# A graph network on one core: the first edge stage's gathers issued from the start, into a ring of 26 batches, and its pipeline reordered

## The chip, the cores and the metric

The kernel runs on one core of a Trainium2 chip. The time is the device time of the whole program in microseconds. Five engines each run their own instruction stream, in order: TensorE (PE) for matmuls and transposes, VectorE (DVE), ScalarE (ACT), GpSimd (POOL), and SyncE (SP), which here only issues DMAs. They wait for each other on semaphores.

## The reference

Two graph layers over 12,500 nodes and 212,500 edges, sorted by destination, with 128 features.

```python
edge_index = jnp.stack([src, dst])
h = jnp.maximum(_layernorm(x, axis=-1), 0.0)
# L0: msg = relu(h[src] + edge_attr); aggr = segment_sum(msg, dst)
#     z = (1 + eps) * h + aggr;  relu(z @ W1 + b1) @ W2 + b2
x = x + _L0_gnn_ref(h, edge_index, edge_attr_128, ...)
h = jnp.maximum(_layernorm(x, axis=-1), 0.0)
# L1: bf = exp(-128 * (dist - mu)**2)
#     bf = ssp(bf @ W1 + b1); bf = ssp(bf @ W2 + b2)       (ssp = softplus - log 2)
#     msg = h[src] * edge_feat * bf * cutoff(dist); node_h = segment_prod(msg, dst)
#     ssp(node_h @ W3 + b3)
x = x + _L1_gnn_ref(h, edge_attr_128, edge_weight, src, dst, ...)
```

## The kernel before, in words

Nodes are padded to 25 groups of 512 (NG = 25, B = 512), edges to 416 batches of 512 (NB = 416, T = 4 tiles of 128). Five stages follow each other:

- **norm**: each node group's rows are loaded by SP, their moments taken on the vector engine (`moments`, L642 to L667) with the reciprocal root refined in small `newton` steps, normed and rectified on ScalarE (`norm`, L384), written to `h0` in DRAM, and transposed into the accumulator `acc` (L673). Then constants are prepared and the edge batches sorted into ones whose destinations fit one window of 128 nodes and others (L685 to L707: a per-edge test on 128x1664 tables, a sum over partitions on TensorE, a reduction at L701).
- **edge stage 1**: for each batch GpSimd gathers 512 rows of `h0` by four indirect DMAs (L330), SP loads the edges, the vector engine adds both (L745), ScalarE rectifies (L412), TensorE sums the messages by a one-hot matrix into a window of `acc` (L550; the vector engine adds it, L755). In the same steps the filter of stage 2 is computed from the distances: Gaussian basis on ScalarE, first layer (L530), exp (ScalarE), cap (vector engine, L737), log (ScalarE), `ssp1` (L772), second layer (L536), the same again up to `ssp2` (L768), and a product with the transposed edges (L777), written to DRAM. One cap and one log serve the first layer of one batch and the second of another, side by side in a 1024-wide pair.
- **node MLP**: two layers over the accumulator (L562, L567), x1 = x + MLP (L793; x loaded from and x1 written to DRAM), a second layer norm, and `h1` written to DRAM.
- **edge stage 2**: again 1664 gathers, from `h1` (the same helper, L330), products and a segmented scan.
- **last**: product with W3, softplus, and the addition of x1, read back from DRAM, on GpSimd (L360).

The order on each engine is written out by hand: `pipeline` (L60 to L71) calls a step function with a step number, and each step does several batches' pieces at fixed lags; there is no planner. On GpSimd, gathers go into four buffers, so batch b waits for the add of batch b-4:

```python
            pool.wait_ge(a_norm, NG)
            for k in range(2):
                pool.wait_ge(h0_out[k], landed(NG, k, 2))
            pool.wait_ge(src_in, 16)
            for b in range(NB):
                wait(pool, added, b - 3)
                gather(b, h0_dram, g0_in)
```

The constants (five of them 0.85 MB tables by edge) are issued by GpSimd ahead of that (L334, L336). The SP queue carries all loads and stores of rows, edges, filters, `h1` and x1 in program order.

Of the kernel before, what the change touches and what calls it, by code (L numbers as in the profile page):

```python
# [7 lines left out]
F32 = mybir.dt.float32  # L24
BF16 = mybir.dt.bfloat16
# [5 lines left out]
P = 128  # L31
T = 4
B = P * T
UNROLL = 4
LN2 = float(np.log(2.0))
LN_EPS = 1e-5
EXP_CAP = 2.0 ** 60
Z_CAP = 40.0
GAMMA = 128.0
ONSET, CUTOFF = 0.8, 1.0  # L40
# [19 lines left out]
def pipeline(engine, n, tail, step):  # L60


    head, whole = 2 * UNROLL, n - n % UNROLL
    for s in range(min(head, whole)):
        step(s, s % UNROLL)
    if head < whole:
        with engine.Fori(head // UNROLL, whole // UNROLL) as turn:
            for u in range(UNROLL):
                step(turn * UNROLL + u, u)
    for s in range(whole, n + tail):  # L70
        step(s, s % UNROLL)  # L71


def program(nc, x_rows, x_cols, src_t, dst_t, prev_t, next_t, dst_rows, base, dist_t, dist_rows,
# [7 lines left out]
    assert NB % UNROLL == 0 and CH <= B  # L82
# [3 lines left out]
    x1_dram = nc.dram_tensor("x1_cols", (NG, P, B), F32, kind="Internal").ap()  # L86
    filt_dram = nc.dram_tensor("filtered_edges", (NB, P, B), F32, kind="Internal").ap()

    with ExitStack() as ctx:
# [6 lines left out]
        def sems(name, n):  # L96
            return [sem(f"{name}{i}") for i in range(n)]

# [18 lines left out]

        place = sb("place", [P, NB, T])
        end_place = sb("end_place", [P, NB, T])
        cut_start = sb("cut_start", [P, NC])  # L120
        cut_rest = sb("cut_rest", [P, NC])
        code = sb("code", [1, NB], I32)

# [4 lines left out]
        ga = [sb(f"gathered{i}", [P, B]) for i in range(4)]  # L128
        eb = [sb(f"edges{i}", [P, B]) for i in range(4)]
        mb = [sb(f"message{i}", [P, B]) for i in range(2)]  # L130
        hot = [sb(f"hot{i}", [P, B]) for i in range(2)]
        spread = [sb(f"spread{i}", [P, B]) for i in range(4)]
        bf = [sb(f"basis{i}", [P, B]) for i in range(2)]

        pair = [sb(f"logs{i}", [P, 2 * B]) for i in range(2)]
        y1, y2 = [t[:, 0:B] for t in pair], [t[:, B:2 * B] for t in pair]
        a1 = [sb(f"hidden{i}", [P, B]) for i in range(2)]
        fo = [sb(f"filtered{i}", [P, B]) for i in range(2)]

        rest_rows, start_rows = mb, [sb(f"start_rows{i}", [P, B]) for i in range(2)]  # L140
        rest = bf + y1
        by_node = y1 + y2
        scan, scan_rows = fo, [sb(f"scan_rows{i}", [P, B]) for i in range(2)]
        src_i = sb("src_i", [P, NC], I32)
# [7 lines left out]


        dst_i = sb("dst_i", [P, NC], I32)
        prev_i = sb("prev_i", [P, NC], I32)
        next_i = sb("next_i", [P, NC], I32)
        dist_e = sb("dist_e", [P, NC])
        base_i = sb("base_i", [P, NB], I32)
        good = sb("good", [P, NB])
# [13 lines left out]
        cuts_ready = sem("cuts_ready")  # L173


        xa_in, xb_in, xc_in = sems("xa_in", 4), sems("xb_in", 4), sems("xc_in", 4)
# [5 lines left out]
        c_z, c_cap, c_exp, c_log, c_ssp, c_sum = (sem("c_" + n) for n in (  # L182
            "z", "cap", "exp", "log", "ssp", "sum"))
        h0_out, h1_out = (sems(n, 2) for n in ("h0_out", "h1_out"))
        x1_out, out_out = (sems(n, 4) for n in ("x1_out", "out_out"))
# [5 lines left out]
        e_in = sems("e_in", 4)  # L191
        dist_in, g0_in, filt_out = sems("dist_in", 4), sems("g0_in", 4), sems("filt_out", 2)
        added, hot0, relu0, turned0, win0, acc0 = (sem(n) for n in (
            "added", "hot0", "relu0", "turned0", "win0", "acc0"))
        squared, basis = sem("squared"), sem("basis")
# [15 lines left out]
            (dist_e[:], dist_t), (iota[:], iota_in), (neg_mu[:], mu),  # L211
            (w01[:], W01), (w02[:], W02), (w11[:], W11), (w12[:], W12), (w13[:], W13),
            (c01[:], b01), (c02[:], b02), (c11[:], b11), (c12[:], b12), (c13[:], b13),
            (dst_i[:], dst_t), (prev_i[:], prev_t), (next_i[:], next_t),
            (base_i[:], base),
        ]
        FIRST, CONSTS = 16 * len(first_consts), 16 * len(consts)
# [11 lines left out]
        def in_edge_order(tile):  # L229

            return tile[:].rearrange("f (p t) -> f t p", t=T)
# [4 lines left out]
        def logs(s, lag, k):  # L236


            first = 0 if live(s, lag, NB) else B
            last = 2 * B if live(s, lag + 2, NB) else B  # L240
            return pair[k][:, first:last]

        @block.sync
        def _(sp):
            def norm_x(s, u):
                if isinstance(s, int) and s == 1:
                    for tile, dram in first_consts:
                        sp.dma_start(tile, dram).then_inc(first_in, 16)
                if live(s, 0, NG):
                    wait(sp, a_norm, s - 3)  # L250
                    sp.dma_start(ga[u][:], x_rows[bass.ds(s, 1)].rearrange("a p c -> (a p) c")).then_inc(xa_in[u], 16)
                if live(s, 3, NG):
                    j, k = s - 3, (u - 3) % 2
                    wait(sp, a_norm, j + 1)
                    sp.dma_start(h0_dram[bass.ds(j * B, B), :].rearrange("(p t) f -> p (t f)", t=T),
                                 mb[k][:]).then_inc(h0_out[k], 16)

            pipeline(sp, NG, 3, norm_x)

            def edges_0(s, u):  # L260
                if live(s, 1, NB):
                    b, r = s - 1, (u - 1) % 4
                    wait(sp, squared, b - 3)
                    sp.dma_start(spread[r][:], dist_rows[bass.ds(b, 1)].rearrange("a c -> (a c)").partition_broadcast(P)).then_inc(dist_in[r], 16)
                if live(s, 2, NB):
                    b, r = s - 2, (u - 2) % 4
                    wait(sp, added, b - 3)
                    wait(sp, e_turned, b - 3)
                    sp.dma_start(eb[r][:], edge[bass.ds(b, 1)].rearrange("a p c -> (a p) c")).then_inc(e_in[r], 16)
                if live(s, 6, NB):  # L270
                    b, k = s - 6, u % 2
                    wait(sp, filtered, b + 1)
                    sp.dma_start(filt_dram[bass.ds(b, 1)].rearrange("a p c -> (a p) c"), fo[k][:]).then_inc(filt_out[k], 16)

            pipeline(sp, NB, 6, edges_0)

            def mlp_0(s, u):
                if live(s, 0, NG):
                    wait(sp, b_x1, s - 3)
                    sp.dma_start(eb[u][:], x_cols[bass.ds(s, 1)].rearrange("a p c -> (a p) c")).then_inc(xb_in[u], 16)  # L280
                if live(s, 4, NG):
                    j = s - 4
                    wait(sp, b_x1, j + 1)
                    sp.dma_start(x1_dram[bass.ds(j, 1)].rearrange("a p c -> (a p) c"), by_node[u][:]).then_inc(x1_out[u], 16)
                if live(s, 7, NG):
                    j, k = s - 7, (u - 7) % 2
                    wait(sp, b_norm, j + 1)
                    sp.dma_start(h1_dram[bass.ds(j * B, B), :].rearrange("(p t) f -> p (t f)", t=T),
# [654 lines left out]
```

## Time and profile before

| | us |
|---|---|
| median of three runs | 4442.9 (4440.0 to 4446.77) |
| the profiled execution | 4445.9 |
| its span | 4444.1 |
| norm, to the first gather | 0 to 86 |
| edge stage 1, to the landing of its last gather | 86 to 2196 |
| node MLP, to the first gather of stage 2 | 2196 to 2283 |
| edge stage 2 | 2283 to 4370 |
| last stage | 4370 to 4444 |

The share of the span in which an engine is busy is 75% for PE, 78% for DVE, 68% for ACT and 73% for POOL. These are means over five stages with different limits, so they are read by stage. The profile does not count the issuing part of a DMA instruction as work of the engine beyond its own row, so idle time just before a row is read together with what released it ("issue" means that the row waited for nothing that the profile shows).

### The profile page before, as it was taken

The numbers are of one execution on the slowest core, as the hardware profiler recorded it, in microseconds if no ns is written. First come the engines' busy times: TensorE is split into PE (matmuls) and PEld (weight loads), VectorE is DVE, ScalarE is ACT, GpSimd is POOL, SyncE is SP. The second block draws the span as 40 slices with busy tenths as digits, with TensorE's granted clock in tenths as the row PEclk, the third lists the DMA queues.
The fourth block names the chain that finished last, engine by engine and source line by source line (L and its number), as shares of the span: only waits on it lengthen the run. The fifth ranks groups of instructions, "written<-read, shape, count | busy, mean of one in ns | idle before, by whom it ended". The sixth has DMA issues, their size and how long they took to land.

```text
span 4444.1 us, 83771 instructions
## 1 busy us (share of the span) xinstructions
PE 3316.7 (75%) x19078; PEld 2432.7 (55%) x19078; DVE 3465.9 (78%) x5782; ACT 3009.5 (68%) x6621; POOL 3234.3 (73%) x3400
## 2 busy tenths in 40 slices
PE   3877777777777777777767777777777777777775
PEld 2555555545555445555436666666666666666663
DVE  7998888989988888888886666666666666666665
ACT  5877777777777777777675555555555555555555
POOL 2777777777777777777547777777777777777775
PEclk9999999999999999999988888888888888888888
DMA  5777777777777777777753333333333333333334
GB/s 196 207 209 207 208 208 207 208 208 208 209 209 207 206 207 208 207 208 208 188 191 107 104 104 104 107 105 105 104 104 106 105 105 105 106 104 106 105 104 151
DMA packets 372825, 705.97 MB, mean 159 GB/s; under 512 B 83216, under 2 KB 83344, under 8 KB 372768
## 3 DMA queue, kind: packets, MB, share of 16 engines
q1 hardware_dynamic: 265104, 482.27, 35.1%
q0 software_dynamic: 107664, 223.19, 21.6%
q14 instruction: 51, 0.42, 0.0%
q8 instruction: 6, 0.10, 0.0%
HBM read 569.86 MB, written 135.27 MB: 159 GB/s over the span
## 4 chain that ended last, share of the span: by engine, by line
POOL 71%; issue 23%; DVE 2%; DMA 1%; ACT 1%; PE 1%; SPq 0%; DVEq 0%; POOLq 0%; ACTq 0%
POOL gathered L330 70%; DMA gathered<-in_x_rows 1%; DVE stats L648 0%; DMA edges<-x_cols 0%; ACT message L384 0%; DVE mean_var L663 0%; DVE logs L737 0%; DVE logs L793 0%; DMA gathered<-h,src_i 0%; DMA h<-message 0%; POOL gathered L360 0%; PE bank L504 0%; DVE newton L657 0%; PE bank L530 0%; ACT logs L407 0%
## 5 line engine op out<-in xcount | busy, mean ns | idle before, releaser
L330 POOL DMA_INDIRECT gathered<-h,src_i x3328 | 3179.4, 955 | 1102.9 <-issue 1013.7
L480 ACT ACTIVATE start_rows<-gathered,cut_start 128x128 f32<-128x128 f32 x1664 | 648.5, 390 | 876.0 <-DMA gathered<-h,src_i 863.9
L504 PE MATMUL bank<-ident,message 128*128 128x128 f32 x3428 | 602.7, 305 | 274.9 <-DVE acc L755 216.1
L853 DVE TENSOR_TENSOR bank<-bank,edges 128x512 f32<-128x512 f32 x416 | 291.0, 700 | 589.9 <-PE bank L504 585.6
L504 PE MATMUL bank<-ident,start_rows 128*128 128x128 f32 x1664 | 323.5, 320 | 562.4 <-ACT message L482 562.2
L407 ACT ACTIVATE logs<-logs 128x1024 f32<-128x1024 f32 (+1 forms) x418 | 440.5, 1054 | 380.9 <-DVE logs L737 380.9
L530 PE MATMUL bank<-basis,w 128*128 128x512 f32 x832 | 470.2, 647 | 242.2 <-ACT basis L436 239.1
L482 ACT ACTIVATE message<-gathered,cut_rest 128x128 f32<-128x128 f32 x1664 | 641.9, 386 | 0.0
L504 PEld LDWEIGHTS bank<-ident,message 128*128 128x128 f32 x3428 | 436.7, 156 | 372.2 <-ACT message L412 305.5
L504 PEld LDWEIGHTS bank<-ident,start_rows 128*128 128x128 f32 x1664 | 198.4, 154 | 655.9 <-ACT message L482 463.0
L605 PE MATMUL bank<-hot,scan_rows 128*128 128x128 f32 x3328 | 548.1, 316 | 0.0
L737 DVE SCALAR_TENSOR_TENSOR logs<-logs,bank 128x1024 f32<-128x1024 f32 (+1 forms) x418 | 504.7, 1207 | 6.7 <-ACT logs L424 2.9
L605 PEld LDWEIGHTS bank<-hot,scan_rows 128*128 128x128 f32 x3328 | 494.9, 228 | 0.0
L745 DVE TENSOR_TENSOR message<-gathered,edges 128x512 f32<-128x512 f32 x416 | 287.9, 692 | 208.9 <-DMA gathered<-h,src_i 207.6
L550 PE MATMUL bank<-hot,message 128*128 128x128 f32 x3328 | 441.3, 276 | 0.0
L536 PE MATMUL bank<-hidden,w 128*128 128x512 f32 x832 | 425.7, 593 | 0.0
L550 PEld LDWEIGHTS bank<-hot,message 128*128 128x128 f32 x3328 | 406.1, 192 | 0.0
L226 DVE TENSOR_TENSOR hot<-bank,end_place 128x512 f32<-128x512 f32 x416 | 282.9, 680 | 89.0 <-PE bank L605 78.6
L504 PE MATMUL bank<-ident,filtered 128*128 128x128 f32 x1664 | 332.8, 337 | 0.0
L504 PEld LDWEIGHTS bank<-ident,edges 128*128 128x128 f32 x1664 | 208.3, 141 | 220.6 <-issue 220.6
L412 ACT ACTIVATE message<-message 128x512 f32<-128x512 f32 x416 | 260.7, 627 | 79.9 <-DVE message L745 74.2
L768 DVE SCALAR_TENSOR_TENSOR filtered<-bank,c12m,logs 128x512 f32<-128x512 f32 x416 | 309.5, 744 | 1.0 <-ACT logs L407 0.7
(105 smaller groups left out, 5092.6 us busy)
## 6 DMA issues: line engine op xcount, KB each, us to landing
spread<-in_dist_rows SPq DMA_DIRECT2D x416, 256.0 KB, 4.1
edges<-in_edge SPq DMA_DIRECT2D x416, 256.0 KB, 3.2
filtered_edges<-filtered SPq DMA_DIRECT2D x416, 256.0 KB, 2.3
edges<-filtered_edges SPq DMA_DIRECT2D x416, 256.0 KB, 2.6
gathered<-h,src_i POOLq DMA_INDIRECT x3328
h<-message SPq DMA_DIRECT2D x50, 256.0 KB, 2.1
gathered<-in_x_rows SPq DMA_DIRECT2D x25, 256.0 KB, 2.7
edges<-in_x_cols SPq DMA_DIRECT2D x25, 256.0 KB, 3.6
```

Of the source, the lines that this page charges most:

```text
L330: pool.indirect_dma_start(out=ga[b % 4][:, t * P:(t + 1) * P], out_offset=None, in_=table, in_offset=bass.IndirectOffsetOnAxis(ap=src_i[:, ...
L407: nc.scalar.activation(z, z, ACT.Ln, bias=0.5, scale=0.5).then_inc(log_pair, 1)
L480: nc.scalar.activation(start_rows[k][:, t * P:(t + 1) * P], ga[u][:, t * P:(t + 1) * P], ACT.Copy, scale=cut_start[:, bass.ds(s * T + t, 1)])
L482: last = nc.scalar.activation(rest_rows[k][:, t * P:(t + 1) * P], ga[u][:, t * P:(t + 1) * P], ACT.Copy, scale=cut_rest[:, bass.ds(s * T + ...
L504: last = nc.tensor.transpose(out_bank[:, t * P:(t + 1) * P], tile_of(t), ident[:])
L530: nc.tensor.matmul(bank[k][:], w11[:], bf[k][:], start=True, stop=True).then_inc(z1_done, 1)
L536: nc.tensor.matmul(bank[2 + k][:], w12[:], a1[k][:], start=True, stop=True).then_inc(z2_done, 1)
L550: last = nc.tensor.matmul(bank[6][:, k * P:(k + 1) * P], mb[k][:, t * P:(t + 1) * P], hot[k][:, t * P:(t + 1) * P], start=(t == 0), stop=( ...
L605: last = nc.tensor.matmul(window, scan_rows[k][:, t * P:(t + 1) * P], hot[k][:, t * P:(t + 1) * P], start=False, stop=(t == T - 1))
L737: V.scalar_tensor_tensor(z, z, EXP_CAP, cap_column.to_broadcast([P, z.shape[1]]), ALU.min, ALU.min).then_inc(cap_pair, 1)
L768: V.scalar_tensor_tensor(fo[k][:], bank[2 + k][:], c12m[:], y2[k][:], ALU.add, ALU.max).then_inc(ssp2, 1)
L853: V.tensor_tensor(bank[k][:], bank[k][:], eb[r][:], ALU.mult).then_inc(start_done, 1)
```

## The change

Six things are done:

1. **Gathers at once.** GpSimd loads only `src_i` and begins to gather; the constants go out on ScalarE's queue. The first 18 batches (PRE) gather raw rows of x. These are normed per edge, in place, by 18 more turns of the norm loop (43 instead of 25). From batch 18 on rows of `h0` are gathered, after a wait for the norm and its writes.
2. **A ring of 26 batches** (`held`) instead of four buffers. From batch 26 on, batch b waits for the add of batch b-26. After issuing batch b, GpSimd waits for the rows of batch b-1 and counts them in a semaphore of its own (`rows_in`), which the adds wait for.
3. **Stage 1's pipeline** has lags of one step. On the vector engine a step is now `ssp1` of batch m+2, `ssp2` of m, cap of m+3, window of m-2, add of m, one-hot of m, product of m. The add reads its edges from PSUM, where TensorE copies them by one matmul with the identity (512 columns). The four transposes of the messages, which only the per-edge path used, are gone (that path transposes for itself). Basis squares and exponentials are done for two batches at once.
4. **Batches are tested and marked** (L685 to L707 before) within the norm loop, four turns apart (`find_bad`, `mark_good`).
5. **x1 stays in SBUF**, in the ring's memory. x is loaded into it in five pieces of 1.31 MB when stage 1 is over; the tables for the cutoff (four of 0.85 MB) are loaded anew behind that, and the loads of filtered edges for stage 2 wait for what is made of them.
6. Loops of the norm, MLP and last stages are written out rather than looped.

```diff
-            for tile, dram in consts:
-                pool.dma_start(tile, dram).then_inc(const_in, 16)
-            pool.wait_ge(a_norm, NG)
-            for k in range(2):
-                pool.wait_ge(h0_out[k], landed(NG, k, 2))
             pool.wait_ge(src_in, 16)
             for b in range(NB):
-                wait(pool, added, b - 3)
-                gather(b, h0_dram, g0_in)
+                if b == PRE:
+                    pool.wait_ge(a_norm, NG)
+                    for k in range(2):
+                        pool.wait_ge(h0_out[k], landed(NG, k, 2))
+                wait(pool, added, b - RING + 1)
+                gather(lambda b: held[:, b % RING * B:(b % RING + 1) * B], b, x_flat if b < PRE else h0_dram, g0_in)
+                if b >= 1:
+                    pool.wait_ge(g0_in[(b - 1) % 4], fills(b - 1, (b - 1) % 4, 4, 64))
+                    pool.sem_inc(rows_in, 1)
...
-            def add_x1(s, u):
-                wait(pool, c_ssp, s + 1)
-                wait(pool, xc_in[u], fills(s, u, 4, 16))
-                wait(pool, out_out[u], fills(s, u, 4, 16) - 16)
-                nc.gpsimd.tensor_tensor(ga[u][:], by_node[u][:], eb[u][:], ALU.add).then_inc(c_sum, 1)
+            for g in range(NG):
+                pool.wait_ge(c_ssp, g + 1)
+                nc.gpsimd.tensor_tensor(x1_of(g), top[g % 4], x1_of(g), ALU.add).then_inc(c_sum, 1)
...
+            for s in range(NG + PRE + 4):
                 if live(s, 4, NG):
...
+                if s == NG + 4:
+                    find_bad()
+                if s == NG + 8:
+                    mark_good()
                 if live(s, 0, NG):
-                    wait(dve, xa_in[u], fills(s, u, 4, 16))
+                    wait(dve, xa_in[s % 4], fills(s, s % 4, 4, 16))
+                elif live(s, 0, NG + PRE):
+                    wait(dve, rows_in, s - NG + 1)
...
+                    wait(pe, e_in[r], fills(b, r, 4, 16))
+                    wait(pe, added, b)
+                    nc.tensor.matmul(bank[5][:], ident[:], eb[r], start=True, stop=True).then_inc(e_copied, 1)
...
-                    turn(bank[5], lambda t: mb[k][:, t * P:(t + 1) * P])
...
+                    wait(dve, rows_in, m + 1)
+                    if isinstance(m, int) and m < PRE:
+                        wait(dve, a_norm, NG + m + 1)
+                    wait(dve, e_copied, m + 1)
+                    wait(dve, win0, m - 1)
+                    V.tensor_tensor(mb[k][:], held[:, bass.ds(slot * B, B)], bank[5][:], ALU.add).then_inc(added, 1)
...
+            for c in range(CHUNKS):
+                wide = NN // CHUNKS
+                sp.wait_ge(added, min(NB - RING + NG // CHUNKS * (c + 1), NB))
+                sp.dma_start(x1[:, c * wide:(c + 1) * wide], x_cols[:, c * wide:(c + 1) * wide]).then_inc(xb_in[c], 16)
+            sp.wait_ge(acc0, NB)
+            sp.wait_ge(filtered, NB)
+            for tile, dram in tables:
+                sp.dma_start(tile, dram).then_inc(tables_in, 16)
```

GpSimd's stream from the end of its start-up to the first gathers that wait for an add, before (`gathered0` to `gathered3` are the four buffers):

```order
L334 DMA src_i<-in_src_t 128x1664
L336 DMA dist_e<-in_dist_t 128x1664
...
L336 DMA base_i<-in_base 128x416
L330 DMA gathered0<-h0,src_i 128x128 [waits h0_out1,src_in,h0_out0,a_norm]
L330 DMA gathered0<-h0,src_i 128x128 x3
L330 DMA gathered1<-h0,src_i 128x128 x4
L330 DMA gathered2<-h0,src_i 128x128 x4
L330 DMA gathered3<-h0,src_i 128x128 x4
L330 DMA gathered0<-h0,src_i 128x128 [waits added]
```

and in the changed kernel (`held` is the ring, `in_x_rows` the raw rows, `g0_in` counts landed rows):

```order
L317 DMA src_i<-in_src_t 128x1664
L312 DMA held<-in_x_rows,src_i 128x128 [waits src_in]
L312 DMA held<-in_x_rows,src_i 128x128 x7
L312 DMA held<-in_x_rows,src_i 128x128 [waits g0_in0]
L312 DMA held<-in_x_rows,src_i 128x128 x3
...
L312 DMA held<-h0,src_i 128x128 [waits g0_in0,h0_out1,h0_out0,a_norm]
...
L312 DMA held<-h0,src_i 128x128 [waits g0_in0,added]
```

The constants have left GpSimd; the wait for the norm moved from the first gather to the 73rd, the first wait for an add from the 17th to the 105th, and every batch from the third on has a wait for landed rows in front of it.

The vector engine's step in stage 1 before, a step of the steady pattern; `code` is the window's place, and the rows between the two groups are the branches of the per-edge path, which is not taken:

```order
L737 SCALAR_TENSOR_TENSOR logs<-logs,bank 128x1024 [waits exp_pair]
L710 TENSOR_LOAD code
L710 ISA x2
L745 TENSOR_TENSOR message<-gathered,edges 128x512 [waits e_in0,g0_in0]
L226 TENSOR_TENSOR hot<-bank,place 128x512
...
L755 TENSOR_TENSOR acc<-acc,bank 128x128
...
L768 SCALAR_TENSOR_TENSOR filtered<-bank,c12m,logs 128x512 [waits filt_out0,log_pair]
L772 SCALAR_TENSOR_TENSOR hidden<-bank,c11m,logs 128x512
L777 TENSOR_TENSOR filtered<-filtered,bank 128x512 [waits e_turned,ssp2]
```

and in the changed kernel, where most small buffers have become parts of one tile `work`:

```order
L702 TENSOR_LOAD code
L702 ISA x2
L744 SCALAR_TENSOR_TENSOR work<-bank,c11m,work 128x512 [waits log_pair]
L748 SCALAR_TENSOR_TENSOR work<-bank,c12m,work 128x512 [waits filt_out1]
L753 SCALAR_TENSOR_TENSOR work<-work,bank 128x1024 [waits exp_pair]
...
L762 TENSOR_TENSOR acc<-acc,bank 128x128
...
L776 TENSOR_TENSOR message<-held,bank 128x512 [waits win0,e_copied,rows_in]
L214 TENSOR_TENSOR work<-bank,place 128x512
L781 TENSOR_TENSOR work<-work,bank 128x512 [waits e_turned,ssp2]
```

The step has the same seven large instructions. The two `ssp` rows, with the wait for the log, moved ahead of the cap, so the log that they wait for is that of the step before; the add moved from second to fifth place, and its second operand from SBUF to PSUM (`bank`).

## Rows read from the trace of the kernel before

**Rows 1.** Busy us and instructions by stretch: PE, PEld, DVE, ACT, POOL, clock, DMA, GB/s.

```profile
86.00:2192.00 2106.00, 1642.55 (x8301) 1056.40 (x8302) 1887.78 (x2912) 1636.83 (x2492) 1598.77 (x1664) 1.00 0.76 207
2283.00:4370.00 2087.00, 1536.11 (x10324) 1304.95 (x10325) 1398.71 (x2078) 1215.00 (x3735) 1579.91 (x1664) 0.83 0.36 104
```

**Rows 2.** The same view for L330 alone: POOL's busy us, clock, DMA, GB/s.

```profile
101.00:2192.00 2091.00, 1586.52 (x1655) 1.00 0.76 207
2301.00:4370.00 2069.00, 1564.65 (x1655) 0.83 0.36 105
```

**Rows 3.** Timeline of POOL: start, us, instruction, in brackets idle before and releaser.

```profile
86.00 2.13 POOL L330 DMA_INDIRECT gathered<-h,src_i  x1 [74.92 <-DMA h<-message]
...
92.10 1.62 POOL L330 DMA_INDIRECT gathered<-h,src_i  x1 [0.30 <-issue]
...
114.03 0.95 POOL L330 DMA_INDIRECT gathered<-h,src_i  x1 [0.30 <-DVE message L745]
...
4390.35 2.53 POOL L360 TENSOR_TENSOR gathered<-logs,edges 128x512 f32<-128x512 f32 x2 [19.99 <-DVE logs L876]
...
4434.01 1.26 POOL L360 TENSOR_TENSOR gathered<-logs,edges 128x512 f32<-128x512 f32 x1 [1.25 <-DMA edges<-x_cols]
```

**Rows 4.** Timeline of the vector engine and POOL around 1000 us.

```profile
1000.09 0.67 DVE L777 TENSOR_TENSOR filtered<-filtered,bank 128x512 f32<-128x512 f32 x1
...
1004.53 0.67 DVE L777 TENSOR_TENSOR filtered<-filtered,bank 128x512 f32<-128x512 f32 x1
...
1007.17 0.69 DVE L745 TENSOR_TENSOR message<-gathered,edges 128x512 f32<-128x512 f32 x1 [0.66 <-DMA gathered<-h,src_i]
1007.38 1.30 POOL L330 DMA_INDIRECT gathered<-h,src_i  x1 [0.30 <-issue]
```

**Rows 5.** Timeline of the vector engine in the norm: two successive groups.

```profile
14.14 0.29 DVE L648 BATCH_NORM_STATS2 stats<-gathered 128x6 f32<-128x128 f32 x1 [0.63 <-ACT rstd L379]
...
16.43 0.29 DVE L648 BATCH_NORM_STATS2 stats<-gathered 128x6 f32<-128x128 f32 x1 [0.62 <-ACT rstd L379]
```

**Rows 6.** Timeline of the vector engine, from the batch test to stage 1's first add.

```profile
91.01 1.89 DVE L696 SCALAR_TENSOR_TENSOR cut_start<-place,cut_start 128x1664 f32<-128x1664 f32 x1
97.75 2.47 DVE L701 TENSOR_REDUCE good<-bank 128x104 f32<-128x416 f32 x4 [4.85 <-PE bank L520]
...
103.67 0.69 DVE L737 SCALAR_TENSOR_TENSOR logs<-logs,bank 128x512 f32<-128x512 f32 x1 [2.16 <-ACT logs L424]
104.28 0.68 DVE L745 TENSOR_TENSOR message<-gathered,edges 128x512 f32<-128x512 f32 x1
```

**Rows 7.** The chain that ended last: start, us, engine and tile.

```profile
116.57 1.23 DVE logs L737
...
144.34 1.23 DVE logs L737
...
2191.08 4.92 DMA gathered<-h,src_i
...
2222.78 1.51 ACT message L384 x4
2224.45 4.51 DMA h<-message
```

**Rows 8.** Timeline of TensorE, from stage 1's last windows to the MLP's first matmul.

```profile
2197.66 1.08 PE L504 MATMUL bank<-ident,message 128*128 128x128 f32 x4 [4.22 <-DVE acc L755]
2198.53 1.91 PE L550 MATMUL bank<-hot,message 128*128 128x128 f32 x8
...
2205.77 3.65 PE L562 MATMUL bank<-acc,w 128*128 128x512 f32 x4 [1.41 <-DVE filtered L768]
```

**Rows 9.** DMA view of the first 30 us: rate in 40 equal slices.

```profile
GB/s 0 0 87 264 236 222 195 180 287 358 378 394 394 373 374 235 213 148 63 231 302 417 426 426 426 440 424 390 399 366 364 194 149 25 333 243 131 0 0 156
```

**Rows 10.** Timeline of the vector engine in the last stage: two successive caps.

```profile
4391.45 0.74 DVE L872 TENSOR_SCALAR logs<-bank,c 128x512 f32<-128x512 f32 x1
4392.90 0.74 DVE L872 TENSOR_SCALAR logs<-bank,c 128x512 f32<-128x512 f32 x1
```

More of the change, by code:

```diff
@@ L57, in landed, with pipeline @@
     return per * len(range(slot, n, ring))
[L60 to L65, printed above, removed]
+def pipeline(engine, n, tail, step, unroll=4):
+    head, whole = 2 * unroll, n - n % unroll - unroll
+    for s in range(min(head, n)):
+        step(s, s % unroll)
     if head < whole:
[L67 to L71, printed above, removed]
+        with engine.Fori(head // unroll, whole // unroll) as turn:
+            for u in range(unroll):
+                step(turn * unroll + u, u)
+    for s in range(max(head, whole), n + tail):
+        step(s, s % unroll)
 def program(nc, x_rows, x_cols, src_t, dst_t, prev_t, next_t, dst_rows, base, dist_t, dist_rows,
@@ L97, in sems, with cut_up @@
             return [sem(f"{name}{i}") for i in range(n)]
+        def cut_up(tile, first, n, width=B):
+            return [tile[:, first + i * width:first + (i + 1) * width] for i in range(n)]
         bank = [ctx.enter_context(nc.psum_tensor(f"bank{i}", [P, B], F32)) for i in range(8)]
@@ L315, in _ @@
-            sp.wait_ge(rest_done, NB)
-            for r in range(4):
-                sp.wait_ge(x1_out[r], landed(NG, r, 4))
-            pipeline(sp, NG, 2, last)
+            for g in range(NG):
+                sp.wait_ge(c_sum, g + 1)
+                sp.dma_start(out[g], x1_of(g)).then_inc(out_out, 16)
             for k in range(2):
@@ L554, in _ @@
-            pe.wait_ge(bad_read, 1)
-            pe.wait_ge(a_acc, NG)
-            pipeline(pe, NB, 4, edges_0)
-            def mlp_0(s, u):
+                    nc.tensor.matmul(bank[2 + k][:], w12[:], a1[k], start=True, stop=True).then_inc(z2_done, 1)
+            pe.wait_ge(bad_read, 1)
+            pe.wait_ge(bias_ready, 1)
+            first_layer(0, 0)
+            pipeline(pe, NB, 5, edges_0, 8)
+            pe.wait_ge(acc0, NB)
+            pe.wait_ge(filtered, NB)
+            for s in range(NG + 2):
@@ L610, in _ @@
             pipeline(pe, NB, 3, edges_1)
-            def last_product(s, u):
-                wait(pe, c_ssp, s - 3)
-                nc.tensor.matmul(bank[u][:], w13[:], acc[:, bass.ds(s * B + 1, B)], start=True, stop=True).then_inc(c_z, 1)
             pe.wait_ge(acc1, NB)
-            pipeline(pe, NG, 0, last_product)
+            for g in range(NG):
+                wait(pe, c_ssp, g - 3)
+                nc.tensor.matmul(bank[g % 4][:], w13[:], acc[:, g * B + 1:(g + 1) * B + 1], start=True, stop=True).then_inc(c_z, 1)
         @block.vector
@@ L710, in code_of, with turn_blocks @@
                 return dve.value_load(code[0:1, bass.ds(b, 1)], min_val=0, max_val=AW - P)
-            def into_acc(first, ready, window, one_edge, done):
+            def turn_blocks(tile):
+                Q = 32
+                V.transpose(blocks[:], tile[:])
+                dve.drain()
+                for q in range(4):
+                    for c in range(4):
+                        V.tensor_copy(rows(turned)[c * Q:(c + 1) * Q, :, q * Q:(q + 1) * Q],
+                                      rows(blocks)[q * Q:(q + 1) * Q, :, c * Q:(c + 1) * Q])
+                dve.drain()
@@ L715, in into_acc @@
+            def into_acc(first, ready, window, one_edge, done, prepare=None):
                 with dve.If(first >= 1):
@@ L862, in _ @@
             dve.wait_ge(acc_ones, NG)
[L863 to L864 removed]
             pipeline(dve, NB, 4, edges_1)
[L868 removed]
+            for s in range(NG + 1):
                 if live(s, 0, NG):
```

583 lines of the change are left out of this document (283 added, 300 removed).

## The prediction

> **What bounds the kernel now.** I read the busy times by stage first [rows 1]. In the edge stages no engine is full: the vector engine is busy 1888 of 2106 us in stage 1 and 1399 of 2087 in stage 2, GpSimd 1599 and 1580. GpSimd's share is misleading, though. It does nothing but issue gathers, 1664 a stage, and between two of them lies a gap of 0.30 us that the profile puts down to "issue" [rows 3]. The reader should see that the gap is 0.30 even at 114.03, where the gather was released by an add on the vector engine. Counted with its gaps GpSimd is always occupied: 1655 gathers in 2091 us are 1.2634 us each in stage 1, and 1655 in 2069 us are 1.2502 in stage 2 [rows 2]. A batch is four gathers: 5.05 and 5.00 us.
>
> Then I asked whether the vector engine could follow a faster supply. Around 1000 us the multiply that closes its step comes at 1000.09 and 1004.53, so a step with no waiting takes 4.44 us; the next add then stands 0.66 us for a gather [rows 4]. At the start, where rows lay ready, the cap recurred every (144.34 - 116.57)/6 = 4.63 us [rows 7]: the loop of exp, cap and log, which runs through ScalarE, was a little longer than 4.44. So stage 1 goes at GpSimd's 5.05, with 0.4 us of room a batch. And up to 86.00 GpSimd is idle, 74.92 us of it waiting for the last write of h0 [rows 3]. That wait is what the change attacks.
>
> **The change, part by part.** The sum is made against the profiled execution, 4445.9 us (span 4444.1); the median is 3.0 lower.
>
> *Early gathers.* The new ring holds 26 batches. Gathers start when src_i is there, and the first 18 batches take raw rows, needing no h0. From batch 26 a gather waits for the add of batch b-26. So GpSimd can issue 104 gathers, 104 x 1.25 = 130 us, before it needs an add. What decides is therefore not when gathers start but when the first add is done: if they start before about 24 us they are through by 154, and from there GpSimd runs unbroken. Gathers at the start of stage 1 cost 1.62 and 2.13 us [rows 3]; some such ones under the norm fit into this slack, since the load of src_i should land near 10 us.
>
> *The first add.* It came at 104.28 [rows 6]. Three things move it. The 18 batches are normed in the same loop as the node groups; two successive groups there are 2.29 us apart (14.14 to 16.43) [rows 5], so 18 x 2.29 = +41.2. The new order has three more caps ahead of the first add; three steps of the first stretch, from the cap at 103.67 to the one at 116.57, took 12.9 us [rows 6, 7]: +12.9. The reduction at 97.75 had stood 4.85 us for TensorE's sums [rows 6]; four norm steps now lie between the question and the answer: -4.85. So the first add begins at 104.28 + 41.2 + 12.9 - 4.85 = 153.5 and is done at 154.2.
>
> *GpSimd from there.* 390 batches remain. I take stage 2's pace, 1.2502: the slow gathers of stage 1, like those at 92.10 and 1007.38, begin under a vector instruction that reads two tiles in SBUF, the comparison of indices at 91.01 and the add at 1007.17 [rows 3, 4, 6], and the new add reads its edges from PSUM. So 390 x 4 x 1.2502 = 1950.3, and the last gather starts at 154.2 + 1950.3 - 1.25 = 2103.3, against 2191.08 [rows 7]: -87.8. With stage 1's 1.2634 it would be 20.6 later; that end stays in the range.
>
> The Trainium skill ("GPSIMD Engine Reference", Key points) says that GpSimd shares its SBUF interfaces with VectorE and contends with instructions of two SBUF inputs; the traces agree so far, 1.2634 where such an add runs and 1.2502 where none does.
>
> *The tail of stage 1.* The last gather lands after 4.92 us [rows 7]; from that landing (2196.00) to the end of the last window matmuls (2198.53 + 1.91 = 2200.44) [rows 8] it is 4.44, of which the four transposes of messages (1.08 at 2197.66) are dropped; with 0.5 for adding the window the tail is 8.9. The filter chain of the last batch, which in before ran on to 2205.77, has by then finished, as it now belongs to an earlier step. First MLP matmul: 2103.3 + 8.9 = 2112.2 against 2205.77, so -93.6 with the part above.
>
> *The wait and increment per batch.* GpSimd now waits for the rows of batch b-1 after issuing batch b. They land within 5 us of the last issue [rows 7], and that is how long the four gathers of b take, so the wait itself is met. Behind it on GpSimd stands the next gather, and every add stands behind that. Its price as an instruction no row shows: from below, nothing, since a gather with a semaphore wait has the same 0.30 gap as one without [rows 3]; from above, a gap of its own, 0.30 x 390 = +119. I take 0.03 us, a tenth of a gap, as it moves no data: +12.
>
> *The MLP.* SP now sends x in five loads (6.55 MB) and four tables (3.41 MB) when stage 1 ends, and the 25 writes of h1 stand behind them on its queue. The best rate in the trace's first 30 us is about 426 GB/s [rows 9]: 9.96 MB take 23.4 us, some 2 more to land. In before the third norm, 2222.78, came 17.0 us after the first MLP matmul; a norm two further on stood for an h1 write of 4.51 us [rows 7]. The third norm is the first to reuse a message tile and needs the first write; at 2129 the loads still run until about 2136. I take +8, from 0 (the loads' share is less, and x1's write traffic is gone) to +18.
>
> The Trainium skill ("DMA: Bandwidth & Descriptors", Queues, rings and completion order) has descriptors of a ring consumed in order; if the writes could overtake the tables instead, the 8 would be 0. No row of before shows a queue this deep.
>
> *Stage 2* keeps its gathers, its order and its engines: nothing. Its edge loads wait for the cut tables, which come out of the same vector work as before while the gathers begin.
>
> *The last stage.* 25 adds on GpSimd ran from 4390.35 to 4434.01 + 1.26, 44.9 us [rows 3], and the last one stood 1.25 for x1 coming back from DRAM. x1 stays in SBUF now. Undisturbed, the cap recurs every 1.45 us (4391.45, 4392.90) [rows 10]: 25 x 1.45 = 36.3, so -8.7.
>
> *At no cost:* copying the edges into PSUM is one matmul of 512 columns where four transposes of messages were, on a TensorE busy 1643 of 2106 us [rows 1]; squares and exponentials 1024 wide halve ScalarE's instruction count there. If that cover fails, it is the rival B.
>
> Sum: 4445.9 - 93.6 + 12 + 8 - 8.7 = 4363.6; as a median, 3.0 lower, **4361**.
>
> **Rivals.**
> *B, the vector engine becomes the bound.* It has 415 steps after 153.5, and is done no later than GpSimd if a step takes under 4.7 us. For it: 4.44 bare, and one-step lags free it from ScalarE's loop. Against: 4.63 was seen [rows 7]; every step still needs cap, log and both ssp in turn, and the edge copy now has to be made between one add and the next. At 4.85 the last add is at 153.5 + 415 x 4.85 = 2166, where GpSimd alone would allow about 2120 (its 12 included): +46, 4407.
> *C, the gathers crawl under the norm.* The norm's vector instructions are small and dense, and some of them read two tiles in SBUF; gathers that met such work took 1.30 to 1.62 us instead of 0.95 [rows 3, 4]. With 0.5 more for each of some 75 gathers issued under the norm, batch 26 is reached at 10 + 130 + 38 = 178 instead of 154: +23, 4384.
> *D, slower than before.* The wait and increment cost a whole gap: 0.30 x 390 = 119 instead of 12, so 4361 + 107 = 4468. GpSimd is the bound, so nothing hides it. The sum without this term is -94; the change loses from 94/390 = 0.24 us a batch.
> *E, it does not get ahead.* If something holds the raw gathers (the ring's release, or the waits for landed rows) until about 86 and the first add comes late all the same, GpSimd starts where it did and ends there; the last stage's 8.7 and the MLP's 8 cancel, the increments add 12, the pace gives back between 0 and 20: around 4444, no difference.
> *F, an earlier first add.* If the three caps overlap the last norms, the first add comes at 140: 4347.
>
> **How the numbers follow.** Main case .64, B .14, C .08, D .07, E .04, F .03. The predicted time is the main one's. Its own range is from 4335 (no cost of the increment, none in the MLP, and a slightly earlier add) to 4400 (stage 1's pace, 0.06 for the increment, 18 in the MLP). With C and F inside and half of B, 4332 to 4425 leaves out D, E and the rest of B, about 2 in 10. A measurement of this kernel can tell about 0.2%, 9 us, from no change. Faster takes in the main case, C, F, and nearly all of B, .86; same is E with the edge of B, .05; slower is D with the far end of B, .09.
>
> **What would show it.** First gather near 10 us; first add near 154 us; no wait of GpSimd on adds after that; 5.0 to 5.05 us a batch between 300 and 2000 us, with no gather over 1.0 us; adds that stop waiting for rows until the lead of 26 batches is used up (at 0.4 us a batch, some 300 batches), then wait for them again; first MLP matmul near 2124 with the 12; a norm in the MLP that stands for an h1 write; last-stage adds 1.45 us apart. Wrong: a gap over 0.40 us at every fourth gather (D), a GpSimd that waits for adds in mid-stage (B), a first add that waits for rows (C).

## The result and the profile after

The changed kernel is slower: 4946.4 us (median, 4935.1 to 4957.2), against 4441.5 us for the kernel before in the same runs; ratio 1.1135, interval 1.1122 to 1.1149. The forecast was 4361 us, and the range ended at 4425. Nearly all of the difference is one wait, which the prediction did not cost.

First what came as forecast. GpSimd's timeline in the changed kernel (start, us, instruction, in brackets idle before and releaser), the vector engine's first add among it:

```profile
11.57 1.00 POOL L312 DMA_INDIRECT held<-in_x_rows,src_i  x1 [9.56 <-DMA src_i<-in_src_t]
...
17.88 0.94 POOL L312 DMA_INDIRECT held<-in_x_rows,src_i  x1 [0.30 <-DMA held<-in_x_rows,src_i]
...
151.82 0.68 DVE L776 TENSOR_TENSOR message<-held,bank 128x512 f32<-128x512 f32 x1
...
152.77 0.94 POOL L312 DMA_INDIRECT held<-h,src_i  x1 [7.07 <-DVE message L776]
...
2577.12 0.94 POOL L312 DMA_INDIRECT held<-h,src_i  x1 [0.30 <-issue]
```

Gathers start at 11.57. The wait for landed rows leaves a gap of 0.30 at 17.88, as between any two gathers [rows 3]. The first add begins at 151.82; 153.5 was forecast. But the last gather starts at 2577.12, where 2103 plus 12 was forecast. The stretch view of the gather line alone (POOL's busy us and instructions, clock, DMA share, GB/s) shows the pace between:

```profile
500.00:2500.00 2000.00, 1212.21 (x1283) 0.91 0.55 168
```

That is 2000/1283 = 1.559 us a gather, 6.24 a batch, against 1.2634 in [rows 2]. GpSimd is not the bound any more: its busy share fell, and the DMA engines are at 0.55 instead of 0.76. Its wait for adds (us in total, times, longest) is the sign that the prediction named for its rival B:

```profile
POOL held L312 <- DVE message L776: 473.3, 169, 7.1
```

The costliest groups of the page, ssp2 of the changed kernel (busy us, mean ns, idle before and its releaser), and below it the page's rows on the stores of filtered edges (count, KB, median us to landing):

```profile
L748 DVE SCALAR_TENSOR_TENSOR work<-bank,c12m,work 128x512 f32<-128x512 f32 x416 | 309.7, 745 | 698.0 <-DMA filtered_edges<-work 698.0
...
work<-in_dist_rows SPq DMA_DIRECT2D x208, 512.0 KB, 5.1
work<-in_edge SPq DMA_DIRECT2D x416, 256.0 KB, 4.0
filtered_edges<-work SPq DMA_DIRECT2D x416, 256.0 KB, 4.5
```

and the same two of before:

```profile
L768 DVE SCALAR_TENSOR_TENSOR filtered<-bank,c12m,logs 128x512 f32<-128x512 f32 x416 | 309.5, 744 | 1.0 <-ACT logs L407 0.7
...
filtered_edges<-filtered SPq DMA_DIRECT2D x416, 256.0 KB, 2.3
```

ssp2 writes a buffer of which there are two; so it waits until the store of two batches ago has landed. In before that cost nothing. Now the vector engine stands 698 us for it, and the store lands in 4.5 instead of 2.3 us (medians). 698 us over 416 batches are 1.68 each, and 4.44 + 1.68 is 6.12, the step that is measured below: the wait is all that was added to the bare step. The chain that ended last, in four batches near 1000 us, shows the loop twice (start, us, what):

```profile
988.76 4.58 DMA filtered_edges<-work
993.37 0.76 DVE work L748
...
994.26 1.10 PE bank L539 x2
...
995.55 1.13 PE bank L520 x8
...
999.75 5.95 DMA filtered_edges<-work
...
1005.73 0.76 DVE work L748
...
1006.62 2.04 PE bank L539 x2
1008.67 1.58 PE bank L520 x8
1010.24 0.86 PE bank L528 x2
1011.10 0.44 PE bank L488 x4
1011.54 0.88 PE bank L510 x2
...
1012.58 0.33 SPq L254
...
1013.00 5.05 DMA filtered_edges<-work
```

Read it downwards from 999.75: a store lands; ssp2 (L748) runs; TensorE, in its order, does the second layer (L539), a window (L520), the edge copy (L528), the transposes (L488) and the first layer (L510); SP, which waits for that first layer before it issues the spread of two batches (L254), issues the spread, and behind it the store (1013.00). The two loops take 10.99 and 13.25 us for two batches each; the mean is 6.12 a batch (415 steps from the first add, 151.82, to the last, 2692.33).

The gathers are not part of it. They ended at 2577.12, and until the last spread, issued at 2653.50, the products of every second batch still came 11 to 12 us apart (2604.18, 2615.14, 2627.36). Where the spreads are over, the vector engine's step is 4.44 us, as read in before [rows 4]:

```profile
2662.31 0.68 DVE L781 TENSOR_TENSOR work<-work,bank 128x512 f32<-128x512 f32 x1
...
2666.75 0.67 DVE L781 TENSOR_TENSOR work<-work,bank 128x512 f32<-128x512 f32 x1
```

TensorE's clock makes the loop longer. The second layer (L539) took 2.04 us at 1006.62 and 1.10 at 994.26. Before the slow one TensorE had stood 3.11 us for ssp2, and from 1007 to 1009 the granted clock was 0.50, the lower of its two levels (1.2 instead of 2.4 GHz). Over the stretch above the clock is 0.91, against 1.00 in before [rows 1]. A mean of 0.91 is 0.18 of the time at the lower level, at which half is lost; of the stage's 2540 us that is some 230 at most, an estimate from these clocks, and it is contained in the 698 us. It is no cause of its own: the clock is 1.00 again in the kernels below in which ssp2 stands 129 us or less.

### The profile page after: what moved, and what is told of

The parts are those of the page before. It is cut to its first block, busy times and chain, and to the rows that moved or that the text cites. A ratio compares the mean times of both kernels' runs of the same rounds, so it can differ in the third digit from the quotient of the medians.

```text
span 4946.2 us, 81431 instructions
## 1 busy us (share of the span) xinstructions
PE 3654.6 (74%) x18246; PEld 2485.0 (50%) x18246; DVE 3475.0 (70%) x6016; ACT 2958.3 (60%) x6313; POOL 3202.9 (65%) x3383
## 4 chain that ended last, share of the span: by engine, by line
POOL 32%; DMA 23%; PE 23%; issue 13%; DVE 5%; SPq 2%; ACT 1%; DVEq 1%; POOLq 0%; ACTq 0%
POOL work L312 32%; DMA filtered_edges<-work 22%; PE bank L520 7%; PE bank L528 5%; PE bank L539 5%; PE bank L510 4%; DVE work L748 3%; PE bank L488 2%; SPq L254 2%; DVE stats L634 1%; DMA work<-in_x_rows 1%; ACT message L366 0%; DVE mean_var L649 0%; DVEq L702 0%; DMA h<-message 0%
## 5 line engine op out<-in xcount | busy, mean ns | idle before, releaser
L312 POOL DMA_INDIRECT held<-h,src_i x1592 | 1505.0, 945 | 967.5 <-DVE message L776 473.3
L312 POOL DMA_INDIRECT work<-h,src_i x1664 | 1579.6, 949 | 520.3 <-issue 506.9
L488 PE MATMUL bank<-ident,work 128*128 128x128 f32 x4992 | 906.6, 312 | 563.0 <-ACT message L468 562.9
L466 ACT ACTIVATE work<-work,cut_start 128x128 f32<-128x128 f32 x1664 | 648.4, 390 | 874.8 <-DMA work<-h,src_i 862.7
L488 PEld LDWEIGHTS bank<-ident,work 128*128 128x128 f32 x4992 | 675.0, 160 | 923.5 <-ACT message L468 463.8
L539 PE MATMUL bank<-work,w 128*128 128x512 f32 x832 | 476.9, 657 | 549.6 <-DVE work L748 549.6
L748 DVE SCALAR_TENSOR_TENSOR work<-bank,c12m,work 128x512 f32<-128x512 f32 x416 | 309.7, 745 | 698.0 <-DMA filtered_edges<-work 698.0
L520 PEld LDWEIGHTS bank<-work,message 128*128 128x128 f32 x3328 | 507.8, 228 | 330.6 <-issue 282.1
L468 ACT ACTIVATE message<-work,cut_rest 128x128 f32<-128x128 f32 x1664 | 641.9, 386 | 0.0
L214 DVE TENSOR_TENSOR work<-bank,place 128x512 f32<-128x512 f32 x832 | 566.2, 681 | 95.9 <-PE bank L592 86.9
L520 PE MATMUL bank<-work,message 128*128 128x128 f32 x3328 | 559.6, 322 | 29.1 <-issue 23.7
L592 PE MATMUL bank<-work 128*128 128x128 f32 x3328 | 557.3, 320 | 0.0
L539 PEld LDWEIGHTS bank<-work,w 128*128 128x128 f32 x832 | 143.5, 192 | 815.0 <-issue 634.9
L528 PE MATMUL bank<-work,ident 128*128 128x512 f32 x832 | 499.4, 686 | 0.4 <-DVE message L776 0.4
L510 PE MATMUL bank<-work,w 128*128 128x512 f32 x832 | 442.3, 614 | 46.2 <-ACT work L389 37.6
L488 PE MATMUL bank<-ident,message 128*128 128x128 f32 x1764 | 339.9, 327 | 54.4 <-ACT message L366 54.4
```

Of the source, the lines that this page charges most:

```text
L214: return engine.tensor_tensor(rows(tile), node_row.unsqueeze(1).to_broadcast([P, T, P]), places.rearrange("p a t -> p (a t)").unsqueeze(2) ...
L312: pool.indirect_dma_start(out=tiles(b)[:, t * P:(t + 1) * P], out_offset=None, in_=table, in_offset=bass.IndirectOffsetOnAxis(ap=src_i[:, ...
L466: nc.scalar.activation(start_rows[k][:, t * P:(t + 1) * P], ga[u][:, t * P:(t + 1) * P], ACT.Copy, scale=cut_start[:, bass.ds(s * T + t, 1)])
L468: last = nc.scalar.activation(rest_rows[k][:, t * P:(t + 1) * P], ga[u][:, t * P:(t + 1) * P], ACT.Copy, scale=cut_rest[:, bass.ds(s * T + ...
L488: last = nc.tensor.transpose(out_bank[:, t * P:(t + 1) * P], tile_of(t), ident[:])
L510: nc.tensor.matmul(bank[k][:], w11[:], basis[u // 2][:, k * B:(k + 1) * B], start=True, stop=True).then_inc(z1_done, 1)
```

## The experiments

Each was compared with the kernel before on the same chip; 4448.7, 4434.4 and 4436.3 us are its medians in the three groups of runs.

**Take the wait away: four buffers.** Two more buffers lie in a table that stage 1 doesn't use.

```diff
-        fo = cut_up(work, 20 * B, 2)
+        fo = cut_up(work, 20 * B, 2) + cut_up(cut_rest, 0, 2)
```

> The changed kernel with four buffers for the filtered edges instead of two (the two more lie in cut_rest, which is idle in stage 1); nothing else is altered. Theory A: stage 1 runs at 6.1 us a batch because the store of batch m must have landed before ssp2 of batch m+2 may write, and from a product to its landed store it is 6 to 8.5 us. With four buffers that wait is met two steps earlier; GpSimd's 5.00 us a batch is the bound again: first add near 152, last gather near 2103, about 4350 us. Rival B: the step itself (TensorE's edge copy between two adds, ScalarE's loop) is over 5 us and the store is only the last of several to end: the wait goes and another of nearly the same length takes its place, at least 5.6 us a batch, over 4600 us.

Measured: 4390.9 us (ratio 0.9871, 0.9854 to 0.9887). 555 us are gone, and ssp2's idle time is 0.0, so theory A holds and rival B falls. 40 us are missing from it, and they stand on GpSimd: 1.2827 us a gather from the 105th to the last of stage 1, against 1.2513 in the next kernel. Its waits for landed rows (us in total, times, longest), here and in the next kernel:

```profile
POOL held L312 <- DMA held<-h,src_i: 49.0, 89, 1.5
...
POOL held L312 <- DMA held<-h,src_i: 26.5, 87, 0.3
```

Most of these times are the ordinary gap of 0.30, so landed rows account for some 22 us. GpSimd's waits for adds and its gaps put down to "issue" grew by 14 and 13 us; what held those gathers is not shown.

**Leave the buffers, move the store.** SP issues the store first in its step, ahead of the edge load and the spread.

```diff
             def edges_0(s, u):
+                if live(s, 5, NB):
+                    b, k = s - 5, (u - 5) % 2
+                    wait(sp, filtered, b + 1)
+                    sp.dma_start(filt_dram[...], fo[k]).then_inc(filt_out[k], 16)
                 if live(s, 0, NB):
...
                     spread(s + 7, u // 2)
-                if live(s, 5, NB):
-                    b, k = s - 5, (u - 5) % 2
-                    wait(sp, filtered, b + 1)
-                    sp.dma_start(filt_dram[...], fo[k]).then_inc(filt_out[k], 16)
```

> The changed kernel with one thing moved on SP's queue: in each step the store of the filtered edges is issued ahead of the edge load and the distance spread, not behind them. Two buffers as before. Theory A, with the queue as the reason of the long landing: the store goes out within 1 us of its product and lands in 2.3 to 3 us; from product to product of one buffer (1 + 2.7 + 3.9)/2 = 3.8 us a batch, under GpSimd's 5.00: about 4350 us, as with four buffers. Rival C, the DMA engines are crowded whatever the order: landing stays near 4.5 to 5 us, (1 + 5 + 3.9)/2 = 4.95 a batch, 4350 to 4400 us but with waits of ssp2 for stores in the trace.

Measured: 4348.5 us (ratio 0.9776, 0.9759 to 0.9792). The timeline around 1002 us:

```profile
1001.54 0.67 DVE L781 TENSOR_TENSOR work<-work,bank 128x512 f32<-128x512 f32 x1
...
1002.38 0.35 SPq L260 DMA_DIRECT2D filtered_edges<-work  x1
```

The store goes out 0.2 us after its product ends; ssp2's idle time before it is 0.0 us in all, so rival C falls. That the store also lands sooner, as the theory has it, is not shown: the store before this one, issued at 997.93, had only to land by the ssp2 that takes its buffer, at 1002.80. The gather line, 500 to 2000 us:

```profile
500.00:2000.00 1500.00, 1133.47 (x1200) 1.00 0.71 218
```

1.2500 us a gather: GpSimd is the bound, at stage 2's pace. Four lines in another place are worth some 600 us (the kernel before was 7 us slower beside this one).

**Which part of the order?** Three kernels, one execution each. With the spreads cut to 16 columns (the basis is then of wrong distances):

> The changed kernel with the distance spreads of stage 1, from the fifth on, cut from 1024 to 16 columns, so that they carry 8 KB instead of 512 KB; the basis is therefore not that of the right distances, and the instructions are the same. Theory A with the queue as the reason: every second store, which now stands behind edge load and spread, lands some 2 to 3 us earlier; the loop of two batches falls from 12.2 to 9.5 us, under GpSimd's 10.0: about 4350 us. If the store's wait for its own issue (SP in order behind TensorE) is what matters, the gain is small: 5.6 us a batch, 4740 us.

4377.3 us: the pace is 1.248 us a gather (1202 in 1500 us), and ssp2 still stands 128.7 us for stores, so that the vector engine ends some 27 us later behind GpSimd than with the store first. The forecast of 4350 had left that out. So the 512 KB ahead of the store are most of the delay; SP still waits for the first layer here.

With the spread behind the store, which takes its bytes and also SP's wait for the first layer out of the store's way:

> The changed kernel with, in each step of SP, the edge load first, then the store, then the distance spread (which stood ahead of the store). Theory, the queue: the store has only the 256 KB of the edge load ahead of it, no spread, and its issue doesn't wait for the first layer on TensorE: as with the thin spread, about 4375 us, with some 130 us of waits of ssp2 for stores left. Rival, SP's waiting in order: the store still waits behind the edge load's wait for TensorE's transposes, which is most of the delay: over 4500 us.

4347.2 us, better than expected; 52.4 us of waits for stores are left. The rival, that the edge load's wait for the transposes is most of it, falls. All the bytes are moved here as in the changed kernel, so it was the spread's place ahead of the store, and not the traffic as such. No run has a spread of 256 KB for each batch in that place, as before had it; what the doubling alone did is not separated.

With ssp2 back near its product:

> The changed kernel with ssp2 of batch m moved from second place of the vector engine's step to behind the add, near the product of its batch, as it stood in before; two buffers and SP's order as in the changed kernel. Theory A: the buffer is taken 2.0 instead of 3.9 us ahead of the end of its product, so the loop of two batches shrinks from 12.2 to about 10.4 us, 5.2 a batch: stage 1 about 370 us shorter, 4580 us. Rival B: no gain, since the step as a whole is too long: over 4900 us.

4668.9 us: 278 us back, where 370 were expected. The lead of ssp2 over its product, which the new order created, is about half of the trouble. ssp2 in the three kernels (thin spread, spread last, ssp2 late):

```profile
L748 DVE SCALAR_TENSOR_TENSOR work<-bank,c12m,work 128x512 f32<-128x512 f32 x416 | 309.9, 745 | 128.8 <-DMA filtered_edges<-work 128.7
...
L748 DVE SCALAR_TENSOR_TENSOR work<-bank,c12m,work 128x512 f32<-128x512 f32 x416 | 311.2, 748 | 54.2 <-DMA filtered_edges<-work 52.4
...
L774 DVE SCALAR_TENSOR_TENSOR work<-bank,c12m,work 128x512 f32<-128x512 f32 x416 | 310.9, 747 | 235.9 <-DMA filtered_edges<-work 235.9
```

The granted clock from 500 to 2000 us is 1.00, 1.00 and 0.96.

**Four buffers and the store first.**

> Four buffers for the filtered edges (e1_four) and the store first in SP's step (e2_store_first) together. e1_four ended 42 us later than e2_store_first because GpSimd itself stood for the landed rows of the batch before (1.2827 us a gather instead of 1.2513). Theory: it is the order of the transfers, edge load, spread and store in one bunch, that lets rows land late, not the four buffers: 1.251 us a gather and about the time of e11_store_first on the same chip. Rival: a vector engine that never waits for the store makes the adds, loads and spreads bunch by itself: 1.28 us a gather, 40 us over e11_store_first.

4344.0 us (one execution), and 1.2502 us a gather. So the slower gathers of the four-buffer kernel came with the order of the transfers, not with the buffers. Why they come with that order stays open.

**What the early gathers are worth.** With the store first and no raw rows (PRE = 0), and with 15 instead of 18 batches of them:

> The kernel of e2_store_first without the early gathers: PRE = 0, so that no raw rows are gathered, GpSimd starts after the norm as in before, and the norm loop has 25 turns and the tail that the batch test needs. Theory (GpSimd is the bound of stage 1 at 1.2502 us a gather as soon as the store no longer delays the vector engine): gathers from about 86, 1664 x 1.2502 = 2080, last gather near 2168 instead of 2104.4; 4348 + 63 = 4411 us. So 63 us of the gain would come from the early gathers and some 25 from the even pace and the shorter tail. Rival: the early start is worth nothing by itself, as first add and store order set the end: about 4350 us.

> The kernel of e2_store_first with 15 instead of 18 batches of raw rows, ring as it was. Theory: the end of stage 1 is the first add plus 390 batches of GpSimd. A turn of the norm loop over a batch takes 2.49 us there, so the first add comes 7.5 us earlier, at 145.1 instead of 152.6; GpSimd, from 11.6 on, is at batch 26 by 141.6 and has no halt at batch 15 (86.6, h0 written about then): 4341 us. Rival: the first add is set by ScalarE's and TensorE's start of the filter, not by the norm's turns: 4348 us.

4408.5 us (ratio 0.9939; 4411 was expected) and 4340.4 us (0.9788). The early gathers of 15 batches are worth 68 us on one chip; the rest of the change, 26 us. With 15 batches GpSimd has no wait for an add: the first add, at 144.11, comes before GpSimd reaches batch 26, at 146.3. (In e12_pre15, the same kernel on another chip, GpSimd got there sooner and its gap at 144.23 is 0.86 us.) The 104 gathers up to there took 134.2 us, not 130, and that limits what a still earlier add can bring. Beside each other on a third occasion:

> The kernel of e2_store_first again, to stand beside e12_pre15 on one chip, since before differed by 0.3% between the two calls. Theory, GpSimd's start: 8 us over e12_pre15. Rival: the 8 us were the chips' difference: no difference to e12_pre15.

> The kernel of e6_pre15 again, beside e11_store_first and e9_early_x on one chip. Theory: the first add stands no longer in GpSimd's way (in e6_pre15 it came at 144.11, and GpSimd, 12.06 plus 134.24 us, reached batch 26 at 146.3); 8 us less than e11_store_first.

4345.0 and 4340.7 us: 4 us, half of what was expected. On this chip the first kernel's wait for an add ended at 150.17 and not at 153.53 as on the other, so the two begin closer together.

**The MLP's queue.** First the tables on GpSimd's queue, with the first basis done in the norm loop:

> The kernel of e6_pre15 with two more moves: the first squares and exponentials of the basis are done by ScalarE inside the norm loop (eight turns after the last node group is loaded) instead of after it, and the four cutoff tables are issued by GpSimd, not ahead of the h1 writes on SP's queue. Theory: the first add comes 4.5 us earlier still, near 140.5, so that GpSimd's own 141.6 decides: -11.7 against e2_store_first in all; the third norm of the MLP no longer stands 9.5 us for the first h1 write: -9. About 4328 us. Rival: the tables still share the DMA engines with the h1 writes, and the wait stays: 4337 us.

4340.2 us, no gain over 4340.4: the theory failed twice. The first add at 141.25 no longer mattered, as just said. And the third norm stood 8.73 us for the first h1 write, where it had stood 9.92: the DMA engines were full, at 400 to 450 GB/s for some 20 us after stage 1, whichever queue the tables were on. The norm, and the rate from 2095 to 2140 us in 40 slices:

```profile
2133.39 1.50 ACT L365 ACTIVATE message<-bank,shift,rstd 128x128 f32<-128x128 f32 x4 [8.73 <-DMA h<-message]
...
GB/s 29 51 44 80 195 89 0 0 0 69 310 319 400 410 444 406 421 447 408 449 417 411 440 402 422 406 443 405 419 415 433 295 377 197 11 0 233 0 233 0
```

Then x earlier:

```diff
+            def edges_and_x(s, u):
+                edges_0(s, u)
+                if isinstance(s, int) and s >= NB - 8:
+                    for g in range(2 * (s - NB + 8), min(2 * (s - NB + 8) + 2, NG)):
+                        x_group(g)
```

> The kernel of e6_pre15 with x loaded for the MLP in 25 pieces of 256 KB, two in each of SP's last steps of stage 1 (a ring slot is free there as soon as its last add is done), instead of in five pieces after the stage; the tables stay behind it on SP's queue. Theory: in e2_store_first and e8_best the DMA engines moved 410 to 440 GB/s for 23 us after stage 1, on whichever queue the tables stood, and the third norm stood 9.5 us for the first h1 write. With 6.55 of the 9.96 MB gone earlier the backlog is 8 us, over before the first h1 write: the wait goes, 9 us less than e12_pre15 on the same chip. Rival: the x pieces delay the last stores and edge loads of stage 1, and the tail gives the 9 us back: no difference to e12_pre15.

4329.2 us (ratio 0.9763, 0.9749 to 0.9776), 11.5 us under its neighbour. The third norm of the MLP, with x late (e12_pre15) and with x early:

```profile
2132.27 1.51 ACT L366 ACTIVATE message<-bank,shift,rstd 128x128 f32<-128x128 f32 x4 [9.55 <-DMA h<-message]
```

```profile
2126.94 1.50 ACT L371 ACTIVATE message<-bank,shift,rstd 128x128 f32<-128x128 f32 x4
```

The wait is gone. The rival has a share in it: the first MLP matmul came 3 us later (2109.30 instead of 2106.31). In these two profiled executions stage 2 begins 6.6 us earlier and the time is 7.6 us shorter, so of the 11.5 us between the medians only some 7 are explained.

This is the fastest version: 107 us less than before, some 617 less than the changed kernel.

## Why the prediction was wrong, point by point

- **First add, 153.5:** 151.82. The number is right, partly by luck: the norm's turn over a batch took 2.49, not 2.29 us, which is 3.6 us more in 18 turns, and the rest of the start took 5.3 us less. Rivals C, E and F fall: gathers began at 11.57, GpSimd was through with 26 batches at 145.7 and stood 7.07 us for the add.
- **The pace, 1.2502:** wrong in the changed kernel (1.559), right once the store was out of the way (1.2500). That the operand in PSUM gave this pace fits the traces and is not tested by itself. The step that failed is that the vector engine follows, at under 4.7 us a step, because its bare step is 4.44 us. The runs showed 6.12: 4.44 and 1.68 of waiting in ssp2 for a store to land. The 4.44 counts the instructions, not what they wait for. ssp2 moved from 2.0 to 3.9 us before the end of its product, its two buffers stayed two, and on SP the spread, doubled to 512 KB, stayed ahead of the store. The diff's order rows show `[waits filt_out1]` alone on ssp2; the prediction listed the squares and exponentials "1024 wide" among the things at no cost and never named the DMA that feeds them, nor what is queued behind it. That TensorE's clock would fall in such a wait was not foreseen either.
- **Rival B** had the right place, a vector engine over 4.7 us a step, but as its cause ScalarE's loop and the edge copy, and 4.85 as its price. The measured step was 6.1: (6.1 - 4.85) x 415 = 519 us off.
- **Wait and increment, +12:** nothing. The median distance across the increment is 1.25 us, as elsewhere. Rival D falls. (Its 0.30 x 390 is 117, not 119; nothing hangs on it.)
- **Tail of stage 1:** with the store first the first MLP matmul came 9.8 us after the start of the last gather (2114.11 against 2104.29); 8.9 was forecast, from parts that add up to 8.8.
- **MLP, +8:** in the changed kernel the third norm came 28.1 us after the first MLP matmul (2738.45 against 2710.35), with 10.21 us of waiting for the h1 write, instead of 17.0 [rows 7, 8]: +11. Right in kind.
- **Last stage, -8.7:** from the last gather to the end 65.1 us (4881.13 to 4946.2) instead of 74.7 (4369.42 to 4444.1): -9.6.

Without the missed wait the sum is the time of the store-first kernel: 4361 less the 12 of the increment is 4349; 4348.5 and 4345.0 were measured. Against the kernel before on the same chip these are 100 and 91 us less, where 94 was forecast, so the sum is good to some 6 us.

## What to carry to other kernels

When instructions are moved, list for each of them not its duration but the buffer that it takes: how many there are, who gives one back, and how long the way back is, through every queue on it. Here that way led through two in-order engines and a DMA queue, and one 512 KB transfer in front of one 256 KB store decided between 11% slower and 2% faster. On a queue like SP's here, what gives a buffer back is issued first, and what is needed seven batches later last.

## What the runs showed of the hardware

- In the changed kernel a store of 256 KB, issued at most 1.7 us behind a 256 KB edge load and right behind a 512 KB broadcast on the same queue, landed in 3.9 to 6.0 us, 5.3 in the median (203 stores of the chain that ended last). In before, where a 256 KB broadcast had been issued some 5 us and an edge load some 3 us earlier (995.72, 998.00, the store at 1000.92), the median was 2.3 us.
- Moving 3.41 MB of tables to another engine's queue brought no earlier end of the wait behind them (2133.39 against 2132.38 us) where all queues together already moved 400 to 450 GB/s.
- A semaphore wait and increment on GpSimd at every fourth gather cost no measurable time (0.30 us gaps with and without).
- In stage 1 of before 109 of 1664 gathers took over 1.0 us, and 105 of them began while the add with two operands in SBUF ran. In the changed kernel, whose add reads one operand from PSUM, there are 5, all while the norm and the batch test ran; one of them, at 87.9 beside the test on whole tables, took 3.8 us. They cost 4.4 us together, which is why the 104 early gathers need 134 and not 130 us.
- TensorE's granted clock fell from 1.00 to 0.50 after 3.11 us of standing for ssp2, and two matmuls that had taken 1.10 us took 2.04.
